# Reordering ScalarE's steps in a software-pipelined graph kernel: X1 ahead of S, squares ahead of the first bank copy, second bank copy behind the copy of y

## The chip, the cores and the metric

The kernel runs on one core of a Trainium2 chip. The metric is the time of the program on the device, in microseconds (us), as the median of several runs. Profiles show one execution each.

## The reference

64 graphs of 128 nodes with 128 features go through two layers, each added to its input and normalized. Cut to what matters:

```python
f_ij  = exp(coeff * (d_ij[..., None] - offsets) ** 2)          # 20 gaussians of each distance
rcut  = 0.5 * (cos(d_ij * pi / 5) + 1) * (d_ij < 5)
y     = x @ w_in2f
W     = (ssp(f_ij @ fw1 + fb1) @ fw2 + fb2) * rcut[..., None]  # ssp(x) = softplus(x) - log 2
agg   = einsum('bjf,bijf->bif', y, W)
x     = layernorm(x + ssp(agg @ ow1 + ob1) @ ow2 + ob2)        # first layer
agg   = einsum('bnm,bmf->bnf', adj / adj.sum(-1), x)
x     = layernorm(x + leaky_relu(agg @ W1.T + b1))             # second layer
```

adj is sparse: most distances are zero, and all zero entries of a graph share one filter row. Only the few nonzero ones of each node are worked out one by one.

## The kernel before

The graphs are taken in 32 pairs. A pair is spread over twelve slots a node, in three groups of four (g = 0, 1, 2). One step `step(u)` of every engine holds a part of six different pairs at once: the selection of neighbours of pair u (and u+1), the hidden layer of the filter of pair u-1, its output and the aggregation of pair u-2, the output layer of pair u-3, the first normalization and the second layer of pair u-4 (n1), and the second normalization of pair u-5 (n2). The loop runs from u = -1 to u = 36. The order inside a step is written out by hand for each engine. Each engine works strictly through its own list, and between engines there are only semaphores: `after(engine, semaphore, n)` waits for pair n.

What the prediction follows, by the names of the profile:

- VectorE (DVE): `Z` (L623, the residual of pair u-4) waits for TensorE's `ow2_mm`; `U` (L652) waits for `out_mm`; `P` (L741) multiplies the filter of one group by y, three times a step (g = 0, 1, 2); L805 to L808 select; `mv` (L632) holds mean and variance; `shift` (L637) needs ScalarE's `rstd` and stands behind the P of g = 1.
- ScalarE (ACT): copies y from PSUM (`YT`, L485), copies the aggregate (`AGG`, L490), fills one of two PSUM banks with the bias (`Wb`, L478, `bias_bank(n, g)`), takes exp and log of the hidden layer (`E`, L499, then `S`, L503; 128x1536 each), copies gathered rows (`YT`, L527), scales `Z` to `X1` (L438, shown as X, two instructions that wait for `shift`), repeats the slot values (`VB`, L532), then `L` and `S2` (L507, L512), `A2K` (L523), the squares `SQ` (L536) and the gaussians `FT` (L538).
- TensorE (PE, its weight loads PEld): per step the filter output of g = 0 (`Wb`), `rank`, the hidden layer (`H<-FT`), the filter output of g = 1, `gather` (`M<-YT,SEL`), scatter of g = 0, filter output of g = 2, keys, ow1, scatter of g = 1, the second layer's aggregation (`H<-ADJ,X`, needs X1), three transposes of VB into M (L1102, `spread`), scatter of g = 2, ow2 (`H<-packed,S`), out (`H<-packed,A2K`), and the product `y` of the next pair (`M<-packed,XT`, `input_rows`), which overwrites M and so waits for the squares.

The two places in TensorE's order that matter most are:

```python
                if on(n1):
                    pe_agg2(pe, s, n1, n1 % RING, n1 % LOADS)
                if on(a):
                    spread(a)
```

Of the kernel before, what the change touches and what calls it, by code (L numbers as in the profile page):

```python
# [48 lines left out]
RING = 3  # L49
# [20 lines left out]
def build(nc, x, xT, adj, adjT, weights, biases, out):  # L70
    ctx = ExitStack()
    with ctx:
        def sb(name, shape, dt=F32):
            return ctx.enter_context(nc.sbuf_tensor(name, shape, dt))
# [4 lines left out]
        def sem(name):  # L79
            return ctx.enter_context(nc.semaphore(name))  # L80
# [79 lines left out]
        Z = sb("Z", [N, G * C])  # L160
# [5 lines left out]
        X1 = sb("X1", [N, RING, G * C])  # L166
# [33 lines left out]
        def pair(t):  # L200
            return t.rearrange("p (g c) -> p g c", g=G)
# [25 lines left out]
        s = {k: sem(k) for k in names}  # L227
# [19 lines left out]
        def after(eng, which, n):  # L247

            if n >= 0:
                eng.wait_ge(which, n + 1)  # L250
# [16 lines left out]
        def on(n):  # L267
            return 0 <= n < PAIRS

        def w_bank(n, g):  # L270

            return (GROUPS * n + g) % 2
# [155 lines left out]
        def act_rstd(act, q, value, k0, k1):  # L428

            act.wait_ge(q["mv_ready"], value)  # L430
            nc.scalar.activation(lnv[:, k0:k1, :], mv[:, k0:k1, :, 1], ACT.Ln, bias=EPSC)
            nc.scalar.drain()  # L432
            nc.scalar.activation(rstd[:, k0:k1, :], lnv[:, k0:k1, :], ACT.Exp, scale=-0.5).then_inc(q["rs_ready"], 1)

        def act_norm(act, q, value, k, src, dst, done):
            act.wait_ge(q["shift_ready"], value)
            for g in range(G):
                last = nc.scalar.activation(dst[:, g * C:(g + 1) * C], src[:, g * C:(g + 1) * C], ACT.Identity,  # L438
                                            bias=shift[:, k, g:g + 1], scale=rstd[:, k, g:g + 1])
            last.then_inc(done, 1)  # L440
# [11 lines left out]
        def _(act):  # L452
# [3 lines left out]
            def w0_gauss():  # L456

                act.wait_ge(v_c1, 1)
                nc.scalar.activation(f0[:, 0:1], noff_c, ACT.Square)
                nc.scalar.drain()  # L460
                nc.scalar.activation(f0[:, 1:2], f0[:, 0:1], ACT.Exp, scale=coef_c).then_inc(a_c1, 1)

            def w0_soft():
                act.wait_ge(v_c2, 1)
                nc.scalar.activation(s0[:, 1:2], s0[:, 0:1], ACT.Exp)
                nc.scalar.drain()
                nc.scalar.activation(s0[:, 2:3], s0[:, 1:2], ACT.Ln, bias=0.5, scale=0.5).then_inc(a_c2, 1)

            def bias_bank(n, g):

                if g == 2:
                    after(act, p_ready[0], n)
                else:
                    after(act, p_ready[g + 1], n - 1)
                if n == 0:
                    act.wait_ge(banks_written, 1)
                    act.wait_ge(c_dma, 32)
                nc.scalar.copy(Wb[w_bank(n, g)][:].rearrange("p (t c) -> p t c", t=PER),  # L478
                               b2_bc.unsqueeze(1).broadcast_to([N, PER, C])).then_inc(b2_ready[g], 1)

            def keep_rows(n):
                after(act, s["y_mm"], n)
                after(act, p_ready[2], n - YS)
                after(act, s["yw0_ready"], n - YS)
                nc.scalar.copy(YT[:, n % YS, 0:2 * G:2, 0:C], pair(M[:, 0:G * C])).then_inc(s["y_ready"], 1)  # L485

            def aggregate(n):
                after(act, s["agg_mm"], n)
                after(act, s["ow1_mm"], n - 1)
                nc.scalar.copy(AGG[:], AG[:, 0:G * N]).then_inc(s["agg_ready"], 1)  # L490

            def negative(n):
                landed(act, loadA, n, 2)
                nc.scalar.activation(negs[:], ADJ[:, n % LOADS, :], ACT.Relu, scale=-1.0,
                                     accum_out=news[:, 0:1]).then_inc(s["neg_ready"], 1)

            def hidden_exp(n):
                after(act, s["h_mm"], n)
                nc.scalar.activation(E[:], HH, ACT.Exp, bias=FB1).then_inc(s["e_ready"], 1)  # L499

            def hidden_soft(n):
                after(act, s["e_ready"], n)
                nc.scalar.activation(S[:, n % RING, :, :], E[:], ACT.Ln, bias=0.5, scale=0.5).then_inc(s["s_ready"], 1)  # L503

            def soft_exp(n):
                after(act, s["ow1_mm"], n)
                nc.scalar.activation(pair(L2[:]), T1, ACT.Exp, bias=OB1, accum_out=news[:, 5:6]).then_inc(s["e2_ready"], 1)  # L507

            def soft_log(n):
                after(act, s["ow2_mm"], n - 1)  # L510
                after(act, s["e2_ready"], n)
                nc.scalar.activation(S2[:], L2[:], ACT.Ln, bias=0.5, scale=0.5).then_inc(s["s2_ready"], 1)  # L512

            def aggregate_and_keys(u):

                lo = 0 if on(u - 4) else G * N
                hi = 2 * G * N if on(u) else G * N
                if on(u - 4):
                    after(act, s["a2_mm"], u - 4)
                if on(u):  # L520
                    after(act, s["keys_mm"], u)
                    after(act, oh_ready[1], u - RING)
                nc.scalar.copy(A2K[:, u % RING, lo:hi], H[:, 2, lo:hi]).then_inc(s["ka_ready"], 1)  # L523

            def overflow_rows(n):
                after(act, s["gather_mm"], n)
                nc.scalar.copy(YT[:, n % YS, 1:2 * G:2, :], GO).then_inc(s["yo_ready"], 1)  # L527

            def repeat_values(n):
                after(act, s["slots_ready"], n)  # L530
                after(act, s["bcast_mm"], n - 1)
                nc.scalar.copy(VB[:], SV[:, n % RING, :].unsqueeze(2).broadcast_to([N, SLOTS, 32])).then_inc(s["vb_ready"], 1)  # L532

            def gaussians(n):
                after(act, s["bcast_mm"], n)
                nc.scalar.activation(SQ[:], M[:, 0:GROUPS * N], ACT.Square, bias=noff_c).then_inc(s["sq_ready"], 1)  # L536
                nc.scalar.drain()
                nc.scalar.activation(FT[:, n % RING, :], SQ[:], ACT.Exp, scale=coef_c).then_inc(s["f_ready"], 1)  # L538

            def step(u):  # L540
                n1, n2 = u - 4, u - 5
                norms = u - LAG["N1"]
                late = u > PAIRS
                if on(u):
                    keep_rows(u)
                if on(u - 3):
                    aggregate(u - 3)
                if on(u + 1) or on(u - 3):
                    after(act, s["flags_ready"], u)
                if on(u - 2) and late:  # L550
                    bias_bank(u - 2, 2)
                if on(u - 3) and late:
                    soft_exp(u - 3)
                    soft_log(u - 3)
                if on(u + 1):
                    negative(u + 1)
                if u == -1:
                    w0_gauss()
                    w0_soft()
                if on(u - 2) and not late:  # L560
                    bias_bank(u - 2, 2)
                if on(u - 1):
                    hidden_exp(u - 1)
                if on(n1) or on(n2):
                    after(act, s["out_ready"], n2 - 1)
                    act_rstd(act, s, norms + 1, 0 if on(n1) else 1, 2 if on(n2) else 1)
                if on(u):
                    overflow_rows(u)
                if on(u - 1):
                    hidden_soft(u - 1)  # L570
                if on(n1):
                    act_norm(act, s, norms + 1, 0, Z, X1[:, n1 % RING, :], s["x1_ready"])
                if on(u):
                    repeat_values(u)
                if on(u - 3) and not late:
                    soft_exp(u - 3)
                    soft_log(u - 3)
                if on(u) or on(n1):
                    aggregate_and_keys(u)
                if on(u - 1):  # L580
                    bias_bank(u - 1, 0)
                if on(u):
                    gaussians(u)
                if on(u - 1):
                    bias_bank(u - 1, 1)

            steps(step)

            act.wait_ge(flag_ready, 1)
# [655 lines left out]
```

## Time and profile before

| | |
|---|---|
| median of 3 runs | 390.95 us (390.8 to 394.3) |
| the profiled execution: its own time | 392.21 us |
| its span in the profile | 390.4 us |
| granted TensorE clock, mean | 0.974 of full speed |
| busy: PE / PEld / DVE / ACT / POOL | 361.0 / 329.4 / 349.3 / 319.6 / 289.6 us |

The span is the stretch from the first to the last instruction of one execution, and the time of that execution has 1.8 us more around it. Busy times of an engine are those of its instructions. An engine that is busy all the time can still be waiting in places shorter than its instructions overlap.

### The profile page before, as it was taken

The page shows a single profiled execution, that of the slowest core. Times are in us where ns is not written, and L with a number is a line of the kernel's source. Part 1 is how long each engine was busy: PE and PEld are TensorE (multiplying, and loading weights), DVE is VectorE, ACT ScalarE, POOL GpSimd, SP SyncE. Part 2 cuts the span into 40 slices and gives each one's busy share as a digit, 9 for nine tenths or more (in the row PEclk, how much of TensorE's full clock was granted, in tenths as well). Part 3 has the DMA queues.
Part 4 walks back from the last instruction along what each step waited for, and adds up shares of the span by engine and source line. Part 5 has one row for each costly group of instructions (what it writes and reads, how often), then busy time and mean ns, then how long its engine had stood idle before and what let it go on. Part 6 is the DMA issues. An engine that isn't in the chain of part 4 may idle for free.

```text
span 390.4 us, 10836 instructions
## 1 busy us (share of the span) xinstructions
PE 361.0 (92%) x3020; PEld 329.4 (84%) x3020; DVE 349.3 (89%) x1682; ACT 319.6 (82%) x683; POOL 289.6 (74%) x678
## 2 busy tenths in 40 slices
PE   4779999999999999999999999999999999998631
PEld 2568999999999999999999999999999999998521
DVE  6758899999999999999999999999999999987432
ACT  3378899999998999998998999999989999886420
POOL 0576868988888888888888888888988888874121
PEclk9999999999999999999999999999999999999955
DMA  6112111222122112112212221211222111100000
GB/s 196 36 46 57 56 44 52 69 71 67 56 69 69 58 55 68 55 58 70 68 55 71 68 65 47 70 62 49 70 70 66 58 43 40 31 21 22 15 15 29
DMA packets 23534, 22.30 MB, mean 57 GB/s; under 512 B 2609, under 2 KB 23345, under 8 KB 23473
## 3 DMA queue, kind: packets, MB, share of 16 engines
q1 hardware_dynamic: 23472, 21.58, 18.4%
q8 instruction: 26, 0.43, 0.5%
q14 instruction: 36, 0.29, 0.3%
HBM read 17.38 MB, written 4.19 MB: 55 GB/s over the span
## 4 chain that ended last, share of the span: by engine, by line
PE 83%; issue 5%; DVE 4%; ACT 4%; POOL 1%; DMA 1%; ACTq 1%; SPq 0%; DVEq 0%; POOLq 0%
PE AG L991 24%; PE H L991 23%; PE Wb L991 22%; PE M L991 10%; PE M L1102 3%; ACT S L503 1%; DVE st L627 1%; POOL OUT L407 1%; DMA packed<-in_weights 1%; POOL Z L356 1%; ACT E L499 1%; ACTq L432 0%; ACT X L438 0%; ACT VB L532 0%; DVE mv L632 0%
## 5 line engine op out<-in xcount | busy, mean ns | idle before, releaser
L991 PEld LDWEIGHTS Wb<-packed,S 128*128 128x128 f32 x768 | 94.1, 193 | 17.0 <-issue 16.9
L334 POOL TENSOR_SCALAR OH<-KEY,SV,RC 128x128 f32<-128x128 f32 x128 | 107.3, 848 | 0.0
L991 PE MATMUL AG<-OH,P 128*128 128x128 f32 x768 | 106.7, 275 | 0.4 <-issue 0.4
L991 PE MATMUL Wb<-packed,S 128*128 128x128 f32 x768 | 105.5, 281 | 0.0
L991 PEld LDWEIGHTS AG<-OH,P 128*128 128x128 f32 x768 | 96.3, 192 | 0.6 <-issue 0.6
L478 ACT COPY Wb<-rows 128x512 f32<-128x512 f32 x96 | 56.3, 587 | 18.3 <-DVE P L741 18.2
L741 DVE TENSOR_TENSOR P<-Wb,YT 128x512 f32<-128x512 f32 x96 | 64.6, 673 | 5.1 <-PE Wb L991 5.1
L334 DVE TENSOR_SCALAR OH<-KEY,SV,RC 128x128 f32<-128x128 f32 x192 | 54.9, 338 | 0.0
L499 ACT ACTIVATE E<-H,packed 128x1536 f32<-128x1536 f32 x32 | 49.1, 1536 | 2.3 <-PE H L991 2.2
L356 POOL TENSOR_TENSOR Z<-V,X 128x256 f32<-128x256 f32 x32 | 23.2, 726 | 34.1 <-DVE V L658 34.1
L503 ACT ACTIVATE S<-E 128x1536 f32<-128x1536 f32 x32 | 47.6, 1486 | 0.0
L407 POOL TENSOR_SCALAR OUT<-Z,rstd,shift 128x128 f32<-128x128 f32 x64 | 28.1, 447 | 9.5 <-DVE shift L637 9.5
L376 POOL TENSOR_TENSOR YW<-YT,W_bc 128x256 f32<-128x256 f32 x32 | 23.2, 726 | 12.9 <-DVEq L709 10.2
L627 DVE BATCH_NORM_STATS2 st<-Z 128x6 f32<-128x128 f32 x128 | 30.6, 280 | 1.1 <-POOL Z L356 0.8
L991 PE MATMUL H<-FT,packed 20*128 20x384 f32 x256 | 30.6, 548 | 0.0
L652 DVE SCALAR_TENSOR_TENSOR U<-H,rn,rows 128x128 f32<-128x128 f32 x64 | 19.5, 346 | 9.9 <-PE H L991 8.6
L438 ACT ACTIVATE X<-Z,shift,rstd 128x128 f32<-128x128 f32 x64 | 27.7, 482 | 0.7 <-DVE shift L637 0.7
L991 PE MATMUL H<-ADJ,X 128*128 128x128 f32 x128 | 21.2, 291 | 7.0 <-ACT X L438 7.0
L991 PE MATMUL M<-packed,XT 128*128 128x128 f32 x128 | 22.9, 305 | 5.1 <-DMA packed<-in_weights 4.3
L991 PE MATMUL AG<-M,YW 128*128 128x128 f32 x128 | 24.7, 275 | 0.0
L991 PEld LDWEIGHTS H<-ADJ,X 128*128 128x128 f32 x128 | 17.6, 199 | 7.9 <-issue 5.2
L387 POOL TENSOR_SCALAR lines<-usq 128x12 f32<-128x12 f32 x96 | 19.5, 203 | 6.3
(133 smaller groups left out, 848.9 us busy)
## 6 DMA issues: line engine op xcount, KB each, us to landing
ADJ<-in_adjT SPq DMA_DIRECT2D x32, 128.0 KB, 2.1
XT<-in_xT SPq DMA_DIRECT2D x32, 128.0 KB, 2.0
X<-in_x SPq DMA_DIRECT2D x32, 128.0 KB, 2.1
ADN<-in_adj SPq DMA_DIRECT2D x32, 128.0 KB, 2.2
result<-OUT SPq DMA_DIRECT2D x32, 128.0 KB, 1.7
packed<-in_weights SPq DMA_DIRECT2D x1, 256.0 KB, 2.8
rows<-in_biases SPq DMA_DIRECT2D x1, 192.0 KB, 3.7
packed<-in_weights SPq DMA_DIRECT2D x1, 140.0 KB, 2.6
```

The source lines that it names most:

```text
L334: return eng.tensor_scalar(into, keys, value, w, ALU.is_equal, ALU.mult)
L356: nc.gpsimd.tensor_tensor(Z2[:], V[:], X1[:, n % RING, :], ALU.add).then_inc(s["z2_ready"], 1)
L376: nc.gpsimd.tensor_tensor(YW0[:, n % RING, :, :], YT[:, n % YS, 0:2 * G:2, 0:C], W0_bc[:].unsqueeze(1).broadcast_to([N, G, C]), ALU.mult). ...
L387: nc.gpsimd.tensor_scalar(lines[:, k, :], usq[:], NEAR[2 * k + 1], NEAR[2 * k], ALU.mult, ALU.add)
L407: last = nc.gpsimd.tensor_scalar(OUT[:, n % RING, g * C:(g + 1) * C], Z2[:, g * C:(g + 1) * C], rstd[:, 1, g:g + 1], shift[:, 1, g:g + 1], ...
L438: last = nc.scalar.activation(dst[:, g * C:(g + 1) * C], src[:, g * C:(g + 1) * C], ACT.Identity, bias=shift[:, k, g:g + 1], scale=rstd[:, ...
L478: nc.scalar.copy(Wb[w_bank(n, g)][:].rearrange("p (t c) -> p t c", t=PER), b2_bc.unsqueeze(1).broadcast_to([N, PER, C])).then_inc(b2_ready ...
L499: nc.scalar.activation(E[:], HH, ACT.Exp, bias=FB1).then_inc(s["e_ready"], 1)
L503: nc.scalar.activation(S[:, n % RING, :, :], E[:], ACT.Ln, bias=0.5, scale=0.5).then_inc(s["s_ready"], 1)
L627: last = nc.vector.bn_stats(st[:, k, g, :], src[:, g * C:(g + 1) * C])
L741: nc.vector.tensor_tensor(P[:, g, :].rearrange("p (t c) -> p t c", t=PER), Wb[w_bank(n, g)][:].rearrange("p (t c) -> p t c", t=PER), y, AL ...
L991: return nc.tensor.matmul(o, w, m, start=start, stop=stop, skip_group_check=skip)
```

## The change

Only ScalarE's list is written in another order; no work of any engine is added. Four edits: `gaussians` is split into `squares` and `gaussians`, the drain between them is replaced by a wait for the squares' own semaphore, and the bank copy of g = 0 goes between the two; the bank copy of g = 1 leaves the end of step u and stands in step u+1 behind the copy of y; `act_norm` (X1) moves from behind `hidden_soft` (S) to ahead of it.

```diff
-            def gaussians(n):
+            def squares(n):
                 after(act, s["bcast_mm"], n)
                 nc.scalar.activation(SQ[:], M[:, 0:GROUPS * N], ACT.Square, bias=noff_c).then_inc(s["sq_ready"], 1)
-                nc.scalar.drain()
+
+            def gaussians(n):
+                after(act, s["sq_ready"], n)
                 nc.scalar.activation(FT[:, n % RING, :], SQ[:], ACT.Exp, scale=coef_c).then_inc(s["f_ready"], 1)
...
                 if on(u):
                     keep_rows(u)
+                if on(u - 2):
+                    bias_bank(u - 2, 1)
                 if on(u - 3):
                     aggregate(u - 3)
...
                 if on(u):
                     overflow_rows(u)
+                if on(n1):
+                    act_norm(act, s, norms + 1, 0, Z, X1[:, n1 % RING, :], s["x1_ready"])
                 if on(u - 1):
                     hidden_soft(u - 1)
-                if on(n1):
-                    act_norm(act, s, norms + 1, 0, Z, X1[:, n1 % RING, :], s["x1_ready"])
                 if on(u):
                     repeat_values(u)
...
                 if on(u) or on(n1):
                     aggregate_and_keys(u)
+                if on(u):
+                    squares(u)
                 if on(u - 1):
                     bias_bank(u - 1, 0)
                 if on(u):
                     gaussians(u)
-                if on(u - 1):
-                    bias_bank(u - 1, 1)
```

ScalarE in the middle of a full step, before: from the copy of the gathered rows to the S2 of the output layer (X1 is the normalized first layer, VB the repeated slot values that TensorE transposes).

```order
167 L527 COPY YT<-M 128x2x146
168 L503 ACTIVATE S<-E 128x1536
169 L438 ACTIVATE X1<-Z,shift,rstd 128x128 x2
170 L532 COPY VB<-SV 128x384
171 L507 ACTIVATE L2,news<-H,packed 128x256
```

The same stretch in the changed kernel:

```order
167 L527 COPY YT<-M 128x2x146
168 L438 ACTIVATE X1<-Z,shift,rstd 128x128 x2
169 L503 ACTIVATE S<-E 128x1536
170 L532 COPY VB<-SV 128x384
171 L507 ACTIVATE L2,news<-H,packed 128x256
```

X1, which waits for shift, now stands in front of S, which does not, and VB stands behind both as it did.

ScalarE at the seam of two steps, before: from A2K to the negatives of the next step (L485 is the copy of y and the first instruction of the next step, L478 are the bank copies).

```order
173 L523 COPY A2K<-H 128x512
174 L478 COPY Wb1<-rows 128x512
175 L536 ACTIVATE SQ<-M,packed 128x384
176 L538 ACTIVATE FT<-SQ,cols 128x384
177 L478 COPY Wb0<-rows 128x512
178 L485 COPY YT<-M 128x2x128
179 L490 COPY AGG<-AG 128x256
180 L494 ACTIVATE negs,news<-ADJ 128x256
```

The same stretch in the changed kernel:

```order
173 L523 COPY A2K<-H 128x512
174 L536 ACTIVATE SQ<-M,packed 128x384
175 L478 COPY Wb1<-rows 128x512
176 L540 ACTIVATE FT<-SQ,cols 128x384
177 L485 COPY YT<-M 128x2x128
178 L478 COPY Wb0<-rows 128x512
179 L490 COPY AGG<-AG 128x256
180 L494 ACTIVATE negs,news<-ADJ 128x256
```

The squares are one bank copy earlier, the copy of y is one bank copy earlier, and the second bank copy stands between y and AGG.

## Rows read from the trace of the kernel before

**Rows 1.** The page: busy time of each engine, and the granted clock in 40 slices.

```profile
PE 361.0 (92%) x3020; PEld 329.4 (84%) x3020; DVE 349.3 (89%) x1682; ACT 319.6 (82%) x683; POOL 289.6 (74%) x678
...
PEclk9999999999999999999999999999999999999955
```

**Rows 2.** Waits from 100 to 300 us: who waited for whom; us, times, longest.

```profile
ACT Wb L478 <- DVE P L741: 7.5, 18, 0.7
ACT lnv L431 <- DVE mv L632: 5.5, 19, 0.3
```

**Rows 3.** Timeline of VectorE, Z of steps 5, 17, 18 and 31: start us, us.

```profile
56.02 0.42 DVE L623 TENSOR_TENSOR Z<-H,XB 128x256 f32<-128x256 f32 x1 [0.80 <-issue]
...
185.37 0.42 DVE L623 TENSOR_TENSOR Z<-H,XB 128x256 f32<-128x256 f32 x1 [0.19 <-issue]
...
196.14 0.43 DVE L623 TENSOR_TENSOR Z<-H,XB 128x256 f32<-128x256 f32 x1
...
336.48 0.42 DVE L623 TENSOR_TENSOR Z<-H,XB 128x256 f32<-128x256 f32 x1
```

**Rows 4.** Timeline of VectorE in step 17.

```profile
188.81 0.15 DVE L808 TENSOR_SCALAR YT<-M 128x2 f32<-128x2 f32 x1
...
190.56 0.67 DVE L741 TENSOR_TENSOR P<-Wb,YT 128x512 f32<-128x512 f32 x1
191.15 0.27 DVE L637 SCALAR_TENSOR_TENSOR shift<-mv,rstd 128x4 f32<-128x4 f32 x1
```

**Rows 5.** Timeline of ScalarE, end of step 16 and step 17.

```profile
184.36 0.59 ACT L478 COPY Wb<-rows 128x512 f32<-128x512 f32 x1
184.88 0.58 ACT L536 ACTIVATE SQ<-M,packed 128x384 f32<-128x384 f32 x1
185.54 0.62 ACT L538 ACTIVATE FT<-SQ,cols 128x384 f32<-128x384 f32 x1
...
186.58 0.36 ACT L485 COPY YT<-M 128x256 f32<-128x256 f32 x1
...
190.84 0.38 ACT L527 COPY YT<-M 128x292 f32<-128x292 f32 x1
191.12 1.48 ACT L503 ACTIVATE S<-E 128x1536 f32<-128x1536 f32 x1
192.51 0.86 ACT L438 ACTIVATE X<-Z,shift,rstd 128x128 f32<-128x128 f32 x2
193.28 0.50 ACT L532 COPY VB<-SV 128x384 f32<-128x384 f32 x1
```

**Rows 6.** Timeline of TensorE's weight loads, step 17.

```profile
185.58 0.52 PEld L991 LDWEIGHTS M<-packed,XT 128*128 128x128 f32 x4
...
187.06 0.10 PEld L991 LDWEIGHTS M<-ramp,ones_h 128*128 128x128 bf16 x1
...
189.14 0.55 PEld L991 LDWEIGHTS M<-YT,SEL 128*128 128x128 f32 x4
...
193.88 0.36 PEld L1102 LDWEIGHTS M<-ident,VB 128*128 128x128 f32 x3
```

**Rows 7.** Timeline of TensorE's matmuls, step 17: y, the aggregation, the transposes.

```profile
185.61 0.68 PE L991 MATMUL M<-packed,XT 128*128 128x128 f32 x4
...
193.55 0.61 PE L991 MATMUL H<-ADJ,X 128*128 128x128 f32 x4
193.99 0.49 PE L1102 MATMUL M<-ident,VB 128*128 128x128 f32 x3
```

**Rows 8.** Timeline of VectorE and ScalarE at 363 us, ScalarE idle until shift.

```profile
363.77 0.16 DVE L637 SCALAR_TENSOR_TENSOR shift<-mv,rstd 128x4 f32<-128x4 f32 x1 [2.47 <-ACT rstd L433]
...
363.97 0.88 ACT L438 ACTIVATE X<-Z,shift,rstd 128x128 f32<-128x128 f32 x2 [0.23 <-DVE shift L637]
```

**Rows 9.** Timeline of ScalarE and of TensorE, step 32.

```profile
353.71 0.86 ACT L438 ACTIVATE X<-Z,shift,rstd 128x128 f32<-128x128 f32 x2
...
354.62 0.71 PE L991 MATMUL H<-ADJ,X 128*128 128x128 f32 x4 [0.77 <-ACT X L438]
```

## The prediction

> **What bounds the kernel now.** I read the page first: TensorE is busy 92% of the span and VectorE 89%, ScalarE 82%, and the granted clock is at its upper level in every slice but the last two [rows 1]. So the body is a steady pipeline in which two engines have no room, and only start and end have gaps. The waits of the body say the same. From 100 to 300 us ScalarE waits 7.5 us for P and 5.5 us for mv, and these are its only sizable waits: a little more than half a microsecond a step of room, and it lies ahead of its rstd, not behind it [rows 2].
>
> Next I took the length of a step from Z, the first instruction of each step on VectorE that waits for TensorE. From step 5 at 56.02 to step 31 at 336.48 there are 26 steps, so 10.79 us each. The one that I follow, 185.37 to 196.14, takes 10.77 [rows 3].
>
> Then I looked for the loop that sets these 10.77 us, in which an engine's end is the next one's start with nothing between. VectorE goes from Z at 185.37 to shift at 191.15 in 5.78 us without a hole; shift stands right behind the P at 190.56, whose 0.67 us end at 191.23, so shift is as early as VectorE's own queue lets it be [rows 3, 4]. At that time ScalarE is already in S, from 191.12. X follows at 192.51 and VB at 193.28, which ends at 193.78 [rows 5]. TensorE loads the first transpose of VB at 193.88 and runs it at 193.99, 0.44 us behind the aggregation at 193.55 that is four matmuls long, so it comes without a gap [rows 6, 7]. From the transposes TensorE runs straight through scatter, zeros and ow2, and the next Z starts at 196.14, which is 2.15 us after 193.99 [rows 3, 7]. So 5.78 + 2.84 + 2.15 = 10.77, and the reader is to see how little room the middle part has: VB ends only 0.10 us before its load. Where TensorE is known to have waited for ScalarE, the load begins 0.12 us after the end of what it waits for: the squares end at 185.46 and the load of y begins at 185.58; the copy of y ends at 186.94 and the load of rank begins at 187.06 [rows 5, 6]. VB is thus just in time already.
>
> **Squares ahead of the first bank copy.** SQ starts one bank copy earlier, 184.88 - 184.36 = 0.52 us [rows 5]. TensorE's product of y no longer waits for it. Its four matmuls take 0.68 us beside the 0.61 of the aggregation's four, so 0.07 us is won there, and at most 0.13 with the late load [rows 6, 7]. The bank copy itself ends at about 185.47 instead of 184.95, and the filter output of g = 0 needs it behind the four matmuls of y, which run until 186.1 or later, so it costs nothing while that 0.5 us of cover lasts. The drain goes: SQ to FT is 0.66 us now, against 0.52 for a copy of like length, so ScalarE is 0.14 us shorter a step [rows 5].
>
> **Second bank copy behind the copy of y.** YT could start when y is there, at about 186.35 instead of 186.58, which takes away rank's wait, some 0.07 us on TensorE. The price is 0.52 us between y and AGG, negs and the bank copy of g = 2. That copy waits for P anyway, 7.5 / 18 = 0.42 us [rows 2]. With y 0.2 earlier, 0.3 of it is used; if y is not earlier, 0.1 us spills over into the 5.5 / 19 = 0.29 us for which lnv waits for mv [rows 2]. Zero, with this cover; should both covers be gone, up to 0.5 us a step. The filter output of g = 1 comes behind rank and the whole hidden layer and finds its bank filled.
>
> **What the two gains are worth.** Together 0.14 to 0.2 us a step on TensorE. But right behind them stands gather, whose load at 189.14 needs VectorE's L808, which ends at 188.96 [rows 4, 6]. With the 0.12 us of reaction it can come 0.06 us earlier, not more. So even alone they would give about 0.06 us a step, bounded by 0 and 0.2.
>
> **X1 ahead of S.** Here the change adds a wait, and everything behind it in ScalarE's queue inherits it. The copy of gathered rows at 190.84 is followed by the next instruction at 191.12 [rows 5]. That can no longer be S, whose input has long been there. It is X, and X needs shift, which ends at 191.15 + 0.27 = 191.42 [rows 4]. How fast does ScalarE react? At 363.77 + 0.16 = 363.93 a shift ends and X starts at 363.97, 0.04 us later [rows 8]. So X starts at 191.46, 0.34 us after the slot in which S starts today. X and S swap their lengths, 0.77 (192.51 to 193.28) and 1.39 (191.12 to 192.51), so VB starts at 191.46 + 0.77 + 1.39 = 193.62 instead of 193.28 and ends at 194.12 [rows 5]. Queued behind are L, S2, A2K, SQ, the bank copy and FT, each 0.34 us later against shift; they find room on TensorE since it shifts too.
>
> The one that waits for VB is TensorE: load of the transposes at 194.12 + 0.12 = 194.24, first matmul 0.03 later (185.58 to 185.61) at 194.27 [rows 6, 7], and 0.07 us lost in refilling an emptied array, as in the four matmuls of y. That is 194.34 where it was 193.99: 0.35 us. X is there a microsecond before TensorE wants it, but X was no wait in a full step; it is early for nobody. VectorE cannot make up for it: Z waits for ow2, which is 0.35 us later, and from Z to shift its 5.78 us have no hole that the change touches. U still waits for out, which follows ow2 as before. So the loop closes at 5.78 + 3.19 + 2.15 = 11.12 us. The gains of the paragraph above lie in another part of TensorE's step and only lengthen its wait at the transposes.
>
> What the row shows is that X waits for a shift that ends after the slot [rows 4, 5]. The Trainium skill (Perfetto Trace Analysis, Tensor Engine Instruction) says that ScalarE's queue is a strict FIFO; by that S and VB cannot slip past a waiting X, and the sum is the 0.35 above; if they could, it would be zero.
>
> **The sum.** Step 4 has no second normalization and step 31 no new keys, so in both VectorE reaches shift earlier and I count no delay. So 26 steps, 5 to 30: 26 x 0.35 = 9.1 us. At the end, step 32: TensorE waits 0.77 us for X [rows 9], and X will be earlier by most of that, being ahead of S; but S, L and S2 are then later, and ow2 behind them wins little. I take 0.2 us, between 0 and 0.8. The filling steps change by a tenth or two either way. Net +8.9 us. On the profiled execution's own time, 392.21, that gives 401.1; this execution lies 1.26 us above the median, and from the median it is 390.95 + 8.9 = 399.8 us. Bounds a step: 0.27, if the array refills for nothing and the reaction to VB is the 0.10 of today, and 0.42, if X reacts as lnv and others with several waits do, some 0.1. With the end these give 397 to 402.
>
> **Rivals.**
> First, faster: ScalarE has 0.7 us of idle time in each step, and what it hands to TensorE late are just SQ and y. If X found its shift ready, the two waits of TensorE would go and nothing would come in their place: 26 x 0.06 = 1.6 us at VectorE's limit (389.4), 26 x 0.16 = 4.2 us if gather gave way too (386.8). It decides at the end of shift: 0.3 us earlier, and it holds. Against it stands that shift is bound to VectorE's own queue. The Trainium skill (Perfetto Trace Analysis, Optimization Strategy) gives this rule: find the gaps of the most contended engine and make what it waits for start sooner. By it the squares and y are the right things to move, and this rival is its outcome; the trace bears it out for these two moves, not for the third.
> Second, no change: the delay of VB falls into slack. There would have to be 0.3 us between VB and its load in most steps; the row has 0.10. 390 to 394.
> Third, more than forecast: AGG, the bank copy of g = 2 and E are late as well, so that ScalarE comes to lnv after mv is ready and rstd and shift are late too. That decides once the 0.42 and 0.29 us of cover in front of it are used up, and costs another 0.1 to 0.3 us a step: 403 to 408.
> That the change is not what it says can be ruled out by the order of the rows.
>
> **How the numbers follow.** Forecast 0.75 (397 to 402), partial cover 0.07 (394.9 to 397), third rival 0.04, second 0.08, first 0.06, of which 0.05 below 387.0. About 1% is what a measurement of this kernel can tell from no change: faster 0.05, same 0.09, slower 0.86. The range of 8 in 10 is 396 to 403.
>
> **What would show it.** In the changed profile, in full steps: X about 0.04 us behind the end of shift, with ScalarE idle about 0.24 us ahead of it (6 us in all); S some 1.1 us later against shift; VB 0.34 later; a new idle of TensorE ahead of the transposes in each of 26 steps, released by VB; Z to shift unchanged at 5.78; Z to Z about 11.1; the load of y no more tied to the end of SQ. The prediction is wrong if Z to Z stays at 10.8, or if the load of the transposes follows the aggregation without a gap.

## The result and the profile after

| | before | changed |
|---|---|---|
| median of 6 runs, us | 391.22 (390.8 to 394.3) | 398.94 (398.06 to 399.29) |
| profiled execution: time, span, us | 392.21, 390.4 | 399.11, 397.3 |
| granted clock, mean | 0.974 | 0.975 |
| mean step, Z of step 5 to Z of step 31, us | 10.79 | 11.07 |

The changed kernel is slower: the ratio is 1.0178, with a 95% interval of 1.0147 to 1.0209. Forecast were 399.8 us, measured are 398.94, which lies in the range of 397 to 402; over the median of before in this table that is 7.7 us, where 8.9 were forecast. The engines do the same work as before.

The page after, its lines of busy time and clock:

```profile
PE 362.7 (91%) x3020; PEld 329.4 (83%) x3020; DVE 350.7 (88%) x1682; ACT 322.3 (81%) x683; POOL 288.3 (73%) x678
...
PEclk9999999999999999999999999999999999999955
```

Beside [rows 1] these lines say almost nothing, since every engine lost only a percent. The waits from 100 to 300 us say more (who waited for whom, us, times, longest):

```profile
PEld M L1106 <- issue: 7.1, 18, 0.5
ACT lnv L431 <- DVE mv L636: 6.0, 18, 0.4
DVE Z L627 <- issue: 4.7, 19, 0.4
PE M L1106 <- ACT VB L532: 4.2, 18, 0.3
ACT Wb L478 <- DVE P L745: 4.2, 18, 0.2
...
ACT YT L485 <- PE M L995: 3.5, 17, 0.2
ACT X L438 <- DVE shift L641: 3.3, 14, 0.2
```

Four waits are new: X for shift, the transposes (L1106) for VB, Z, which now waits in every step, and the copy of y (L485), which stands one bank copy earlier and now waits for y itself. The copy that waits for P has 0.23 us of room left where it had 0.42 [rows 2]. TensorE's busy time in these 200 us, before and after:

```profile
100.00:300.00 200.00, 199.81 (x1743) 185.05 (x1742) 196.67 (x945) 181.88 (x389) 167.60 (x386) 1.00 0.21 64
...
100.00:300.00 200.00, 195.84 (x1700) 180.81 (x1699) 192.62 (x920) 179.55 (x380) 162.54 (x381) 1.00 0.21 61
```

The columns are the stretch and its length, busy us with instruction counts of PE, PEld, DVE, ACT and POOL, granted clock, DMA share and GB/s. The clock is 1.00 in both, so no part of the loss in this stretch is the clock's.

Step 17 after, on VectorE, answers to [rows 3, 4]:

```profile
188.62 0.42 DVE L627 TENSOR_TENSOR Z<-H,XB 128x256 f32<-128x256 f32 x1 [0.39 <-issue]
...
193.82 0.67 DVE L745 TENSOR_TENSOR P<-Wb,YT 128x512 f32<-128x512 f32 x1
194.41 0.27 DVE L641 SCALAR_TENSOR_TENSOR shift<-mv,rstd 128x4 f32<-128x4 f32 x1
...
199.69 0.42 DVE L627 TENSOR_TENSOR Z<-H,XB 128x256 f32<-128x256 f32 x1 [0.22 <-issue]
```

On ScalarE, to [rows 5]:

```profile
193.99 0.21 ACT L433 ACTIVATE rstd<-lnv 128x4 f32<-128x4 f32 x1
194.10 0.38 ACT L527 COPY YT<-M 128x292 f32<-128x292 f32 x1
194.72 0.88 ACT L438 ACTIVATE X<-Z,shift,rstd 128x128 f32<-128x128 f32 x2 [0.23 <-DVE shift L641]
195.50 1.47 ACT L503 ACTIVATE S<-E 128x1536 f32<-128x1536 f32 x1
196.88 0.49 ACT L532 COPY VB<-SV 128x384 f32<-128x384 f32 x1
```

And on TensorE, to [rows 7]:

```profile
188.81 0.61 PE L995 MATMUL M<-packed,XT 128*128 128x128 f32 x4
...
196.68 0.61 PE L995 MATMUL H<-ADJ,X 128*128 128x128 f32 x4
197.51 0.52 PE L1106 MATMUL M<-ident,VB 128*128 128x128 f32 x3 [0.22 <-ACT VB L532]
```

Follow the loop. Z to shift is 194.41 - 188.62 = 5.79, as before. Shift ends at 194.68 and X starts at 194.72, 0.04 later. VB ends at 197.37, the transposes start at 197.51 with TensorE idle before them, and the next Z is at 199.69. The chain of the changed kernel tells the same without any arithmetic; here are its pieces in this step, ahead of and behind shift:

```profile
193.90 0.59 DVE P L745
194.49 0.20 DVE shift L641
194.69 0.02 issue
194.72 0.03 ACT X L438
...
195.59 1.38 ACT S L503
196.97 0.41 ACT VB L532
197.38 0.14 issue
197.51 0.52 PE M L1106 x3
```

Before, 83% of the chain that ended last was TensorE. Now the chain goes once around all three engines:

```profile
PE 83%; issue 5%; DVE 4%; ACT 4%; POOL 1%; DMA 1%; ACTq 1%; SPq 0%; DVEq 0%; POOLq 0%
...
DVE 45%; PE 20%; ACT 18%; issue 14%; POOL 1%; DMA 1%; ACTq 0%; DVEq 0%; SPq 0%; POOLq 0%
```

### The profile page after: what moved, and what is told of

It is laid out like the page before. It is cut to its first block, busy times and chain, and to the rows that moved or that the text cites. A ratio compares the mean times of both kernels' runs of the same rounds, so it can differ in the third digit from the quotient of the medians.

```text
span 397.3 us, 10804 instructions
## 1 busy us (share of the span) xinstructions
PE 362.7 (91%) x3020; PEld 329.4 (83%) x3020; DVE 350.7 (88%) x1682; ACT 322.3 (81%) x683; POOL 288.3 (73%) x678
## 4 chain that ended last, share of the span: by engine, by line
DVE 45%; PE 20%; ACT 18%; issue 14%; POOL 1%; DMA 1%; ACTq 0%; DVEq 0%; SPq 0%; POOLq 0%
ACT S L503 10%; DVE P L745 8%; PE AG L995 7%; DVE OH L334 5%; DVE st L631 5%; PE Wb L995 4%; DVE U L656 4%; PE M L1106 4%; DVE SEL L809 4%; ACT X L438 4%; PE H L995 3%; ACT VB L532 3%; DVE Z L627 3%; DVE mv L636 3%; DVE ns L650 3%
## 5 line engine op out<-in xcount | busy, mean ns | idle before, releaser
L478 ACT COPY Wb<-rows 128x512 f32<-128x512 f32 x96 | 57.0, 594 | 11.4 <-DVE P L745 11.3
L995 PE MATMUL M<-packed,XT 128*128 128x128 f32 x128 | 21.1, 291 | 4.7 <-DMA packed<-in_weights 4.0
L995 PE MATMUL M<-YT,SEL 128*128 128x146 f32 x128 | 24.2, 314 | 0.9 <-DVE SEL L809 0.9
L1106 PE MATMUL M<-ident,VB 128*128 128x128 f32 x96 | 17.2, 290 | 8.2 <-ACT VB L532 8.2
```

The costliest lines, as they stand in the source:

```text
L995: return nc.tensor.matmul(o, w, m, start=start, stop=stop, skip_group_check=skip)
L1106: last = nc.tensor.transpose(M[:, g * N:(g + 1) * N], src, ident[:])
```

## The experiments

All times are medians in us; each ratio is against runs of the kernel before on the same chip, with its 95% interval. Step is the mean of the 26 steps from the Z of step 5 to the Z of step 31 in the profiled execution.

| run | ScalarE's order | VectorE's order | time | ratio | step |
|---|---|---|---|---|---|
| changed kernel | squares, bank copy, X1 | as before | 398.94 | 1.0178 (1.0147 to 1.0209) | 11.07 |
| e1 | squares, bank copy | as before | 391.07 | 0.9989 (0.9972 to 1.0005) | 10.78 |
| e2 | X1 | as before | 398.28 | 1.0178 (1.0150 to 1.0207) | 11.07 |
| e3 | as before, S waits for shift | as before | 399.86 | 1.0217 (1.0185 to 1.0250) | 11.10 |
| e4 | as changed | shift early | 387.95 | 0.9916 (0.9888 to 0.9944) | 10.65 |
| f1 | as before | shift early | 389.48 | 0.9931 (0.9910 to 0.9953) | 10.66 |
| f2 | squares, bank copy | shift early | 389.87 | 0.9928 (0.9897 to 0.9958) | 10.65 |
| f3 | as changed | shift and select early | 389.76 | 0.9925 (0.9896 to 0.9953) | 10.59 |
| f4 | as changed | mean and variance early, shift not | 395.98 | 1.0098 (1.0066 to 1.0131) | 10.97 |
| g1 | as before | shift and select early | 389.01 | 0.9924 (0.9899 to 0.9949) | 10.61 |
| g2 | e4 again | | 388.01 | 0.9916 (0.9889 to 0.9942) | 10.65 |
| g3 | f3 again | | 388.60 | 0.9927 (0.9901 to 0.9953) | 10.59 |

The kernel before was at 391.16, 392.27 and 391.5 beside the three batches, so ratios and steps are to be compared, not medians across batches.

### e1: the change without X1

```diff
                 if on(u):
                     overflow_rows(u)
-                if on(n1):
-                    act_norm(act, s, norms + 1, 0, Z, X1[:, n1 % RING, :], s["x1_ready"])
                 if on(u - 1):
                     hidden_soft(u - 1)
+                if on(n1):
+                    act_norm(act, s, norms + 1, 0, Z, X1[:, n1 % RING, :], s["x1_ready"])
```

> The changed kernel with X1 put back behind S; squares and second bank copy stay where the change put them. My account (X1's wait for shift, handed on through S and VB, is the whole loss; the other two moves win a little until gather waits for VectorE): Z to Z 10.7 to 10.75 us, no idle of TensorE ahead of the transposes, 389 to 390.5 us, 8 to 10 us faster than the changed kernel. Rival (the second bank copy or the squares cost time of their own by making AGG, the g = 2 copy and E late): 393 us or more. Rival of the unhindered gain: 386.8 us.

It came out at 391.07, no different from the kernel before, and 0.6 above the expected stretch. The loss is gone, so X1's move is what costs. But the small gain that I expected of the other two moves is missing. TensorE in a step of e1, with its weight loads and ScalarE's X:

```profile
190.89 0.87 ACT L438 ACTIVATE X<-Z,shift,rstd 128x128 f32<-128x128 f32 x2
```

```profile
187.41 0.55 PEld L995 LDWEIGHTS M<-YT,SEL 128*128 128x128 f32 x4
...
191.25 0.53 PEld L995 LDWEIGHTS AG<-OH,P 128*128 128x128 f32 x4
191.81 0.52 PEld L995 LDWEIGHTS H<-ADJ,X 128*128 128x128 f32 x4
```

```profile
187.45 0.73 PE L995 MATMUL M<-YT,SEL 128*128 128x146 f32 x4
...
191.81 0.71 PE L995 MATMUL H<-ADJ,X 128*128 128x128 f32 x4
```

X ends at 191.76 and the load that needs it starts at 191.81. Four matmuls fill 0.44 us until the next group starts [rows 7], so this load was due 0.44 or 0.45 behind 191.25 and came 0.56 behind it; and the four matmuls take 0.71 where they took 0.61 (one loss of some 0.1 us, seen in both records). TensorE waits for X here. It waits at gather too, as the prediction had said: the load at 187.41 comes 0.07 us after VectorE's L812 ends at 187.34, and the four matmuls take 0.73 where they took 0.66 in the same place of step 17 before. So the two moves did take away the waits at y and rank, and TensorE stopped for about as long in two other places, at gather for VectorE and at the aggregation for X.

### e2: X1 alone

```diff
                     overflow_rows(u)
+                if on(n1):
+                    act_norm(act, s, norms + 1, 0, Z, X1[:, n1 % RING, :], s["x1_ready"])
                 if on(u - 1):
                     hidden_soft(u - 1)
-                if on(n1):
-                    act_norm(act, s, norms + 1, 0, Z, X1[:, n1 % RING, :], s["x1_ready"])
```

> The kernel before with X1 ahead of S and nothing else. My account: the loop shift, X, S, VB, transposes, ow2, Z sets the step alone, so Z to Z is 11.07 us as in the changed kernel and the time within 1 us of it, 398 to 400 us. Rival (the loss is a joint effect of all moves): below 396 us. Rival (the two other moves do give their gain back beside it): above 401 us.

It is as slow as the changed kernel, with the same ratio and the same step. The two other moves neither cost nor give anything measurable beside it. The shares of the chain are no proof of the loop by themselves: in the profile of e2, with the same step, TensorE still has 79% of the chain that ended last.

### e3: only the wait

```diff
+                if on(n1) and on(u - 1):
+                    act.wait_ge(s["shift_ready"], norms + 1)
                 if on(u - 1):
                     hidden_soft(u - 1)
```

> The kernel before in its own order (S ahead of X1), with one added wait: S waits for shift of the same step. It needs no such value; only the wait is tried apart from the order. My account (it is the wait in the queue, not who stands first): VB comes as late as in the changed kernel, Z to Z 11.0 to 11.1 us, 398 to 401 us. Rival (X1's place itself costs, for example since S late holds up something): no more than 1 us above the kernel before.

One added wait in the kernel before, with nothing moved, costs all that the change costs. Shift on VectorE, and what follows on ScalarE:

```profile
185.69 0.27 DVE L639 SCALAR_TENSOR_TENSOR shift<-mv,rstd 128x4 f32<-128x4 f32 x1
```

```profile
185.38 0.38 ACT L527 COPY YT<-M 128x292 f32<-128x292 f32 x1
186.00 1.48 ACT L503 ACTIVATE S<-E 128x1536 f32<-128x1536 f32 x1 [0.24 <-DVE shift L639]
187.39 0.86 ACT L438 ACTIVATE X<-Z,shift,rstd 128x128 f32<-128x128 f32 x2
188.16 0.49 ACT L532 COPY VB<-SV 128x384 f32<-128x384 f32 x1
```

S starts 0.04 us after the end of shift, and the idle ahead of it is 0.24, where it is 0.23 ahead of X in the changed kernel. Here TensorE meets the delay already at X. Its transposes then start 0.20 us behind the end of VB instead of 0.14 and take 0.49 instead of 0.52, which makes the 0.03 us a step by which e3 is the slower of the two.

### e4: shift early

On VectorE, in the changed kernel:

```diff
-                if on(a1):
-                    keys(a1)
                 if on(n1) or on(n2):
                     after(v, s["st_ready"], norms)
...
                     last.then_inc(s["mv_ready"], 1)
+                if on(a1):
+                    keys(a1)
...
-                if on(b2):
-                    times_y(b2, 1)
                 if on(n1) or on(n2):
                     v_shift(v, s, norms + 1, k0, k1)
+                if on(b2):
+                    times_y(b2, 1)
```

> The changed kernel, with VectorE's order altered so that shift comes earlier: mean and variance ahead of the keys of the next pair (0.63 us), shift ahead of the P of g = 1 (0.59 us). Shift should end some 0.6 us earlier against Z, held by rstd. My account: X then waits less than the slot costs, VB is 0.2 us earlier than in the kernel before, the idle ahead of the transposes is gone, Z to Z 10.7 us, 388 to 390.5 us. Rival (X1 ahead of S costs by itself, through S or A2K being late): 396 us or more. Rival (VectorE's altered order makes the P of g = 1 or the keys late): between.

The idle of TensorE is gone and the kernel is faster than both, 0.9916 of the one before, although X1 still stands ahead of S. On VectorE and ScalarE:

```profile
183.71 0.42 DVE L627 TENSOR_TENSOR Z<-H,XB 128x256 f32<-128x256 f32 x1
...
188.93 0.14 DVE L641 SCALAR_TENSOR_TENSOR shift<-mv,rstd 128x4 f32<-128x4 f32 x1
```

```profile
188.77 0.38 ACT L527 COPY YT<-M 128x292 f32<-128x292 f32 x1
189.11 0.88 ACT L438 ACTIVATE X<-Z,shift,rstd 128x128 f32<-128x128 f32 x2
...
191.27 0.49 ACT L532 COPY VB<-SV 128x384 f32<-128x384 f32 x1
```

Shift ends at 189.07, 5.36 us behind Z instead of 6.05, and X starts 0.04 us later with no wait that the profile lists. VB starts 7.56 behind Z, before both the 7.91 of [rows 3, 5] and the 8.26 of the changed kernel. The time, 387.95 us, and the step, 10.65, came out a little lower than the 388 to 390.5 and the 10.7 that were expected.

### f1 and f2: the early shift without X1's move, and without any

> The kernel before with only VectorE's order altered as in e4 (mean and variance ahead of the keys, shift ahead of the P of g = 1); ScalarE as before. If the hand-over from VectorE through ScalarE to the transposes was the whole loop, X and VB now come 0.4 us earlier and squares with them, and ScalarE's order no longer matters: Z to Z 10.65 us, within 1 us of e4, 387 to 389. Rival (the change's order of ScalarE carries part of e4's gain): 389.5 or more.

> e1 (squares and second bank copy moved, X1 behind S) with VectorE's altered order. In e1 TensorE waited for X, which ended 0.05 us before the load that needs it. With lnv 0.4 us earlier that is gone: Z to Z 10.65 us, 387 to 389 us, like e4. Rival (X1 ahead of S is worth something once shift is early, since it hands X over earlier): 1 us or more above e4.

Both have e4's step within 0.01 us. Their ratios, 0.9931 and 0.9928, lie within the interval of e4's 0.9916. (The medians, 389.48 and 389.87, are above the 387 to 389 that were expected; the kernel before stood 1.1 higher in that batch too.) So the gain is VectorE's: an early shift is worth 0.7 to 0.8%, and with it ScalarE's order, before or changed, makes no difference that can be measured.

Where does the gain come from? In e4 VB is 0.35 us earlier than in the kernel before, but the step is only 0.13 us shorter. TensorE in f1, y and gather of one step:

```profile
194.64 0.61 PE L991 MATMUL M<-packed,XT 128*128 128x128 f32 x4
...
198.15 0.73 PE L991 MATMUL M<-YT,SEL 128*128 128x146 f32 x4
```

With the squares and the bank copy in their old places, the four matmuls of y take 0.61 us instead of 0.68 [rows 7]: with shift early, TensorE no longer waits for the squares in most steps. In exchange it waits for VectorE at gather, 0.73 instead of 0.66.

### f3, g1, g2, g3: select early too

On VectorE, on top of the early shift:

```diff
-                if on(n1):
-                    v_sums(v, n1)
                 if on(a):
                     select(a)
+                if on(n1):
+                    v_sums(v, n1)
```

> e4 with select one instruction (the sums of adj, 0.33 us) earlier on VectorE, so that gather on TensorE cannot be held by L808. If gather is what bounds e4, Z to Z falls by up to 0.1 us, 385 to 387 us. If VectorE's own list is full, as Z right behind rn with no hole suggests: no more than 0.5 us from e4.

> The kernel before (its ScalarE order) with both of VectorE's alterations, early shift and early select. f3 with the changed ScalarE order has steps of 10.59 us. If ScalarE's new order (squares, second bank copy, X1) is worth something once VectorE hands over early, this one has longer steps, 10.65 or more, and is over 1 us slower than f3. If it is worth nothing: 10.59 to 10.62 and within 0.5 us of f3.

> e4 again on the chip of g1 and g3, so that the three can be compared: 0.991 to 0.993 of the kernel before, 10.65 us a step.

> f3 again beside g2. Its steps were 0.06 us shorter than those of e4, 26 of them 1.7 us; if that reaches the time, it is 1 to 2 us faster than g2, if noise of start and end hides it, within 1 us.

The step falls to 10.59 with the changed ScalarE order and 10.61 with the old one, from 10.65. Gather was thus a bound of 0.06 us in e4, as f3's first theory said. In g3 it is back at 0.66 us:

```profile
185.70 0.66 PE L995 MATMUL M<-YT,SEL 128*128 128x146 f32 x4
```

In that step of g3 y, the aggregation and the transposes take 0.61, 0.61 and 0.49 us, so TensorE has none of the stops left that were followed here. That suggests that 10.59 us is about the length of TensorE's own list and that no earlier hand-over shortens it further; no run tested that. The shorter step does not reach the time, and f3's 389.76 missed the 385 to 387 that went with that theory: f3 and g3 have ratios of 0.9925 and 0.9927 beside e4's 0.9916, and intervals of half a percent. The 1.7 us that 26 shorter steps should give are inside that; g3 came out 0.6 us slower than g2, not 1 to 2 faster. Whether ScalarE's new order is worth the 0.02 us a step between g1 and g3 is open. None of these versions is shown better than e4, which is 0.9916 in both of its batches.

### f4: mean and variance early, shift not

```diff
-                if on(a1):
-                    keys(a1)
                 if on(n1) or on(n2):
                     after(v, s["st_ready"], norms)
...
+                if on(a1):
+                    keys(a1)
```

> The changed kernel with mean and variance ahead of the keys on VectorE, but shift left behind the P of g = 1. rstd comes earlier, shift does not, since VectorE's queue holds it. My account (the end of shift decides): as slow as the changed kernel, 397.5 to 399.5 us, Z to shift 5.78. Rival (ScalarE's rstd or its wait for mv is the hinge): 389 to 394 us.

It took 395.98, between what the two theories said, 1.5 us below mine. The waits show which is the mechanism: with mv early ScalarE does not wait for mv any more, and waits for shift all the longer. From 100 to 300 us:

```profile
ACT X L438 <- DVE shift L641: 9.9, 18, 0.6
```

And on VectorE:

```profile
188.33 0.42 DVE L627 TENSOR_TENSOR Z<-H,XB 128x256 f32<-128x256 f32 x1 [0.15 <-issue]
...
193.56 0.67 DVE L745 TENSOR_TENSOR P<-Wb,YT 128x512 f32<-128x512 f32 x1
194.15 0.15 DVE L641 SCALAR_TENSOR_TENSOR shift<-mv,rstd 128x4 f32<-128x4 f32 x1
```

Shift starts 5.82 behind Z, but it takes 0.15 and not 0.27, and so ends at 5.97 where it ended at 6.06 in the changed kernel (194.68 - 188.62). That is 0.09 us, and the step is 0.10 shorter. The end of shift is the hinge, to a hundredth; my expectation had looked at its start.

## Why the prediction was right, and where it was off

**The loop.** Z, shift, X, S, VB, transposes, ow2, Z was named as what would set the step, and it does: in the changed kernel's chain, and in e2, where X1 moved alone gives the whole loss. e3 shows that it is the wait, handed down ScalarE's queue, and not the order as such. The Trainium skill's sentence on the queue (Perfetto Trace Analysis, Tensor Engine Instruction: strict FIFO) agrees with the changed kernel's rows: S, whose input E was there at 193.32 us, did not start while ScalarE stood idle for 0.23 us, but behind X at 195.50.

**The size.** Forecast were 0.35 us a step and 9.1 in the body. The profiled executions differ by 11.07 - 10.79 = 0.285 a step, 7.4 us. Of the sum, Z to shift (5.78, measured 5.79), X's reaction (0.04), X and S (0.77 and 1.39, measured 0.78 and 1.38), VB (0.50, measured 0.49) and the load behind it (0.12, measured 0.11) held. The mis-sized term is the refilling of an emptied array, put at 0.07: the three transposes take 0.52 us where they took 0.49 [rows 7], so it is 0.03. The full 0.07 to 0.10 is seen in front of the aggregation, in e3. The other part is the base: the step that I followed has 10.77 us, the mean of before is 10.79, because some of its steps are longer than the loop, such as the one from 174.34 to 185.37. ScalarE and TensorE in that step:

```profile
179.97 0.21 ACT L433 ACTIVATE rstd<-lnv 128x4 f32<-128x4 f32 x1 [0.35 <-issue]
...
182.67 0.71 PE L991 MATMUL H<-ADJ,X 128*128 128x128 f32 x4
```

There rstd started 0.34 us after the end of lnv, for a reason that the profile does not show. X ended at 182.62, and TensorE's aggregation stood waiting for it (0.71 instead of 0.61). In the other long step, from 271.58 to 282.60, it is FT that starts 0.36 us late, and rank that waits for the copy of y.

**Start and end.** Spans differ by 6.9 us and the body by 7.4; step 32 takes 9.76 us before and 9.50 after, from Z to Z, where 0.2 was put for the end. TensorE's wait of 0.77 for X [rows 9] is gone in it, and 0.51 of it came back as a wait of ow2 for S2, as said.

**Squares and second bank copy.** Their direct effects are there: in the changed kernel the load of y is free of SQ and the four matmuls take 0.61 instead of 0.68 [rows 7], and ScalarE still waits for P and for mv, so the covers held. The step that failed is what they would be worth alone: 0.06 us a step, limited by gather. e1 has 0.01 and no measurable time. The wait at gather came as said, but it took only a part of the gain. The rest went at X. I had written that X was no wait in a full step. In the step that I followed it was none, but its end at 193.37 lay 0.07 us ahead of the load at 193.44, which in e1 starts 0.05 us after X; in the long step from 174.34 it already was one. So what TensorE won ahead of it was lost there.

**The rivals.** The first (389.4 or 386.8) decides at the end of shift, "0.3 us earlier, and it holds". e4 tried it and the mechanism is right: with shift 0.7 us earlier the loss turns into 0.8% of gain. But f1 and f2 show that this gain is not from ScalarE's new order, which was the rival's reason. The rule of the Trainium skill that was set beside it (Perfetto Trace Analysis, Optimization Strategy: find the gaps of the most contended engine and make its dependencies start sooner) led to the squares and to y, and moving those gave nothing in e1; the gain came only with an earlier shift, the hand-over that bounded the loop. The second, slack ahead of the transposes, and the third, a late rstd, did not come.

## What to carry to other kernels

In an in-order queue an instruction that waits delays all behind it, so before moving one forward compare the end of what it needs with the slot it gets; one of the followers may be the hand-over of another engine's loop. When an engine is full to the last tenth, work out the closed loop through all engines from one event to its next occurrence, and look for every hand-over with less than a tenth of a microsecond of room, not only the tightest: removing one wait leads to the next. Here the instruction to move was the producer's: shift, a 0.15 us operation queued behind a P of 0.59 us whose own start 0.07 us later cost nothing that e4 shows.

## What the runs showed of the hardware that was not expected

The time by which a group's record grows when TensorE stopped for a short wait ahead of it is not the same everywhere. For the three transposes it was 0.03 us (0.52 instead of 0.49), for the four 128x128 f32 matmuls of y 0.07 [rows 7], for the four of the aggregation 0.10, in e3 and e1:

```profile
188.30 0.71 PE L993 MATMUL H<-ADJ,X 128*128 128x128 f32 x4
188.85 0.49 PE L1104 MATMUL M<-ident,VB 128*128 128x128 f32 x3
```

Between y and the aggregation, 0.03 us of that is where the record begins: behind a stop the first matmul of y begins 0.03 us after its load (185.58 and 185.61 [rows 6, 7]), that of the aggregation with it (191.81 and 191.81 in e1).

The same small VectorE operation, shift on 128x4, is recorded with 0.27 us in the changed kernel, where its input rstd ends 0.21 us before it starts (194.20 and 194.41), and with 0.15 in f4, where rstd ends 0.66 us before it. A fresh input alone does not explain that, since e4 has 0.14 with rstd ended 0.06 before. The cause stays open; its end, not its start, was what the account had to go by.
